# A decoder layer on one core: one merged order of thirteen instruction streams against another

## The diff under test

The generators, the waits, the buffers and the instructions of each step stay as they are; only the string changes. Both strings have each letter the same number of times. At the head, the new string takes both weight conversions and the four transposes and the first q/k/v product (qkv) of the first row before the first one-hot compare of e; in the old one a first decode chunk of 16 matmuls lies ahead of qkv. In the fifth line, the w steps between the last `x_copy` (whose transpose releases the reload of x1 from DRAM) and the first `x2` (which waits for that reload) lie further apart, with 19 e between them where the old string has 4. From the last z on both are alike.

```diff
@@ -49,18 +49,18 @@
 DOWN_PIECES = ((0, 4), (4, 8), (8, OC))
 
 MERGE = (
-    "AAweeAeeeeAeAAAAAAAeeeAAeAeeewAeeeeAAeeeAAmmAeeeeeeemmAmAmmmmwAAmeemeeAeemAmAeememmeemmAAmmeAeeeemeeeeeeeeeemm"
-    "eeeAmmeeeemeAmeeeeeeeeeeeemeAeeeememmeeeeemeeeeeemeemeemememeeemememmmemmeeeemweeeeeeeweweeeweeeeeeeeeeBwwwwBB"
-    "eewweeBewwBBBBBeBeeweeweeeeBeeeeBeeBeweeeweeBBwBewwBeneeBwwneeeeeeewwwwneeeeeewweeeeeeeeeweewneeeeeeeewwwwenee"
-    "eeeeeeBBnwwwwwwwenwwnwwBnBneeeewneweBeeeeeeeeeeBewBennnwwnwwwwnBeBneeeeewneewweeeeeeeeeweneeeeneeeeweeBweeeeee"
-    "wweeeeeewewBwnwwewwnBewewwnnewneeeeennweexeBneeeeeneneeeneeewneeeeneenwweeeeneenewwwenewwwwwnnnxnwwwwnnnwwwxwf"
-    "xxxfffxfxfxxffxCCxfxfCfffCfCCCCCCfCxxCxfffCCffxCfxxfCCofffxooCxfoCxxfxxxxfoxofxxxoxfxxfxCxxxoCffxxxxfxxCffxxox"
-    "xxxoxxoooCxxxxxfCxfofoxoffoxfoCxCxfCfoCoxCfoxfoCxffffooxfxfxxxxoxyCfffofxxoxfxfxffxxxofoooxxxofooxoxoxfoxxfoxf"
-    "fxxoxfoxxofooyoyyfyfxyffyDyfyffyyyfyDfDyyDyDDyDDDDDyffDfDyyDDfffDyDggggygypgypyyypgypyypgyDDgpyypyyggpyygpDgyD"
-    "gDgppgygDDyypypgyyggggpgypyyDgyygyypDpDypyyyyyygpDgpDggyggypggpgyyggggppygggygygyypggyggDyypygggpygpDpgypgyygp"
-    "gpgggggpyyyyyygpgppgggggpypyyyzpygpypgygpyygpgygypyygggggzggyzzggzgzzzzhhhzzzzzzhzhhhhhzhhzhhhzhhhhhhzhzhzhhzh"
-    "zhzhhhzzhzzhzzhzhzzzhhzhzhhhzzzhzzzhhhhzzzzzhzzhhzhzhhzzzzzhhhhhzzhhzhhhzzhhzhzzzhzzhhzzhzzhhzzzzzzhzzhzhzzzzh"
-    "hhhzhhhzzzzzhzzzhzhhiiiiiiiiiiiiiiiiiiiiiiiiiiiiiiiiiiiiiiiiiiiiiiiiiiiiiiiiiiiiiiiiiiiiiiiiiiiiiiiiiii")
+    "AAAeAAeAAAAAAwAAAeeAeeeeeAeAAeeAAmeemeeAeemememmemmAmAAmAemeeeeAeemmmemmAmemAAmeeemeememeAeeeeeeAememeeememmee"
+    "eeeeeeAeeeeeAeemeeeeeemmmeeeememmemeeemmeeeeemeeeeeeeeemmeeeemwmweeemmeeeeeeemeeweeeweeweeeeweeeeeeBwewweeeeBe"
+    "BweeeeeeweweeeeeeeeeweeBeeewBBBBBwBBeeeweeBBeeeeewBwewBeBBeewwnewenwBeeneeweenweweweeeBneenwewwwwnwBnwenwwBBne"
+    "eeeBeBnwBenewwnwwewwnewwwnwBBewnweennwnewweweeeeeewneeeeeeeweeeeeweeeBneeeeneeBeewwnwnwwneneneeeeeeeeeewewwwee"
+    "eeewwweewBeeeeeewBewweeeneeewewneeeeeweeeennweeeeneeeeeeeeexnwewneeweenwweeeenneeeweewewwnewnwenwwnwwxxnwwwnnx"
+    "fffxxffffCxfxCCxfxffffxxxxCCxCfCCCxCfCxffxCfCxCfCfxffxCCfxxffffffxfxxxoxxooxCxfCxxxoxoxofxxfCxxxxxxxfxooCoxCxx"
+    "xoffxxxxxoffxxoxfxfxffffCfxxfxoCfffxCfoxxxxxfoxxxoxfoxxxoCCxxxoxoxxxfxffxCfoCfoxfffffffxfofofxxxooCfxxCffooyoo"
+    "ffxxoofxoofoooyyooooofofoyfyyfffDyyDyyDfffyDDDyyyDgyDDDDggyggyggyyyyDgggDggDygDyygyggyDygyDgggggggDypyygyDgyyg"
+    "ygyggpyDyygypygyyygygDyyypgggygyyppgyggppyggyypypgpyygypgpygyygDyDypgDgyyypDgggDpggygggpggyggypyypyypyyyygppyD"
+    "ggyygygyygyppgyDyDDggpgpypgDggyypyyppgyyppzpgpgppgzppppyppppgzzzgzggzzzhzhzzzhhhzhhhzzhhhhzhhhzhhhhhzzhhhhhhzz"
+    "zhzzhzzhhhhzzzzhhhhzzzzhhzzzhhzhhzzzhzzzzhzzhhzhhzhzzzzzzhzhhhhzhzzhhhhzzhhhhzzzzhzzhzzzhzhhzzzzhhhhzzzhzzzzzz"
+    "zzhhhhhhzzhzzzzhzzhhiiiiiiiiiiiiiiiiiiiiiiiiiiiiiiiiiiiiiiiiiiiiiiiiiiiiiiiiiiiiiiiiiiiiiiiiiiiiiiiiiii")
 
 
 def prepare_steps(b):
```

## What the kernel has to compute

```python
x = x + attn(layernorm(x))       # q,k,v = x@W.T+b, 16 and 8 heads of 32; rotary; per token:
                                 #   feats = [sin(p), cos(p)] of p = (x/|x|) @ R.T, for q and k
                                 #   kv = einsum('bhsf,bhsd->bsfd', kp, v)
                                 #   out = einsum('bhsf,bsfd->bhsd', qp, kv); out @ Wo.T + bo
x = x + expert(layernorm(x), side, ctx)
                                 # two int8-style products: columns smoothed by sqrt(max|x|/max|w|),
                                 #   rows rounded to 127 steps, a = silu(gate)*up between them
x = x + ffn(layernorm(x))        # w = lut[idx], 16 values; (silu(x@Wg.T) * (x@Wu.T)) @ Wd.T,
                                 #   512 -> 1376 -> 512
```

## The kernel as it stood

| | before |
|---|---|
| median of 3 runs | 825.49 us |
| the profiled execution's own time | 821.43 us |
| its span | 819.6 us |
| PE (TensorE matmul) busy | 751.3 us, 92% |
| DVE / ACT / POOL busy | 491.7 / 328.1 / 179.2 us |
| chain that ended last: PE | 64% |
| longest group of waits of PE | 28.4 us in 11 waits, decode matmuls for DVE's one-hots |

### One profiled run, no edit

How to read it: one execution, slowest core, us unless ns; L and a number is a source line. 1 busy time by engine, 2 the same in 40 slices (tenths; PEclk the granted TensorE clock), 3 DMA queues, 4 the chain that set the end, 5 groups by cost and what they waited for, 6 DMA issues and landing times.

```text
span 819.6 us, 13208 instructions
## 1 busy us (share of the span) xinstructions
PE 751.3 (92%) x5472; PEld 376.9 (46%) x5472; DVE 491.7 (60%) x915; ACT 328.1 (40%) x514; POOL 179.2 (22%) x123
## 2 busy tenths in 40 slices
PE   1879889889898799999999999999999999999988
PEld 0434343435344355455554545455544555444443
DVE  4747866897688785786775754765633746421111
ACT  3544774858459445243441233343212333112200
POOL 1063300031132002434320033441101212002210
PEclk9899999999999899999999999999999999999999
DMA  9533243523225143111108311101234010400011
GB/s 284 165 83 86 68 102 111 172 63 104 80 63 145 43 142 124 58 43 36 58 10 282 111 31 40 40 14 53 90 90 128 1 52 31 150 26 1 1 45 59
DMA packets 71067, 67.34 MB, mean 82 GB/s; under 512 B 22682, under 2 KB 47771, under 8 KB 71007
## 3 DMA queue, kind: packets, MB, share of 16 engines
q1 hardware_dynamic: 71006, 66.49, 26.7%
HBM read 51.80 MB, written 14.68 MB: 81 GB/s over the span
## 4 chain that ended last, share of the span: by engine, by line
PE 64%; DVE 10%; issue 9%; ACT 6%; DMA 6%; POOL 4%; SPq 1%; POOLq 0%; DVEq 0%; ACTq 0%
PE cb L889 32%; PE fb L889 14%; DVE dec L736 3%; POOL rn L512 2%; PE qb L1009 2%; PE qb L1027 2%; PE cb L922 2%; PE cb L910 2%; PE fb L955 2%; DMA xa<-xperm 2%; PE fb L962 1%; PE fb L971 1%; ACT onehot_src L581 1%; PE qb L994 1%; DMA hT<-x_dram 1%
## 5 line engine op out<-in xcount | busy, mean ns | idle before, releaser
L512 POOL TENSOR_TENSOR rn<-rn,mhalf 128x24 f32<-128x24 f32 x16 | 72.0, 4502 | 187.0 <-DVE rn L755 187.0
L889 PE MATMUL cb<-down,hT 128*128 128x512 f16 (+1 forms) x462 | 103.0, 379 | 2.7 <-POOL hT L528 2.7
L910 PE MATMUL cb<-dec 128*128 128x512 f16 x264 | 71.2, 396 | 30.3 <-DVE dec L736 28.4
L736 DVE TENSOR_SCALAR dec<-onehot_src 128x1024 f16<-128x1024 f16 x264 | 93.6, 426 | 8.1 <-PE cb L922 5.1
L889 PE MATMUL cb<-x3T,gate_h 128*128 128x512 f16 (+1 forms) x312 | 92.8, 379 | 2.8 <-DVE x3T L864 1.9
L889 PE MATMUL cb<-x3T,up_h 128*128 128x512 f16 (+1 forms) x312 | 92.9, 379 | 0.0
L528 POOL TENSOR_TENSOR hT<-sil,hT 128x512 f16<-128x512 f32 (+1 forms) x44 | 52.1, 1184 | 180.6 <-ACT hT L565 180.6
L889 PE MATMUL fb<-wqkv_h,xnT 128*128 128x512 f16 x256 | 83.9, 390 | 0.0
L889 PEld LDWEIGHTS cb<-down,hT 128*128 128x128 f16 (+1 forms) x462 | 45.0, 98 | 55.3 <-POOL hT L528 3.2
L922 PE MATMUL cb<-dec 128*128 128x512 f16 x264 | 66.8, 394 | 0.5 <-ACT down L593 0.5
L869 DVE TENSOR_TENSOR sil<-sil,cb 128x512 f32<-128x512 f32 (+1 forms) x39 | 26.7, 685 | 60.6 <-PE cb L889 60.5
(11 more groups left out here) (161 smaller groups left out, 1214.2 us busy)
## 6 DMA issues: line engine op xcount, KB each, us to landing
sil<-gidx SPq DMA_DIRECT2D x20, 256.0 KB, 3.9
dec<-uidx SPq DMA_DIRECT2D x20, 256.0 KB, 3.9
xa<-xperm SPq DMA_DIRECT2D x16, 256.0 KB, 4.5
xa<-xnat SPq DMA_DIRECT2D x4, 1024.0 KB, 5.0
x_dram<-xa SPq DMA_DIRECT2D x16, 256.0 KB, 3.6
sil<-x_dram SPq DMA_DIRECT2D x16, 256.0 KB, 2.8
out<-sil SPq DMA_DIRECT2D x16, 256.0 KB, 2.0
dec<-sideT SPq DMA_DIRECT2D x3, 1024.0 KB, 6.8
```

Source lines behind the costliest of these rows:

```text
L512: nc.gpsimd.tensor_tensor(rn[:], rn[:], mhalf[:], ALU.pow).then_inc(rn_ready, 1)
L736: last = V.tensor_scalar(onehots[:, g % RING, v, :], onehot_src[:, b % 2, :], float(2 * (2 * m + v)), None, ALU.is_equal)
L889: last = T.matmul(dst, a, b, start=start and n == 1, stop=stop and n == total)
L910: last = T.matmul(cb[:, 0, :], table[:, 2 * m + v, :], onehots[:, g % RING, v, 0:DEC], start=m + v == 0, stop=2 * m + v == PAIRS - 1)
```

## Forecast, written ahead of the run

The prediction took PE to bound the kernel, busy in 751.3 of 819.6 us. Head +1.5, reload -6 and elsewhere +1.5 sum to -3 us, giving 822 us, range 812 to 834.

## On the chip

The edit saved 1.0% of the run time.

The new order takes 815.04 us (median of 6 runs, 813.79 to 818.26) where the old one takes 824.06 us (6 runs, 821.37 to 827.31). The ratio is 0.9895, 95% interval 0.9863 to 0.9927: 1% faster.

A forecast was written before the change was run, and what follows sets the result against it.

The forecast's parts named there:

- That PE has the time and only its gaps can change: Whole kernel: PE busy 751.3 of 819.6 us; a new order can only open or close 68 us of idle time.
- The head loses 1 to 2 us: Head: qkv starts about 2 us earlier, but 16 matmuls, about 3.8 us, are still owed; loss 1 to 2 us.
- The reload wins 5 to 7 us: Reload of x1: 19 decode steps, not 4, close most of a 6 us gap and win back about 2 us of clock.
- The 1 to 2 us lost elsewhere: Rest of the first 320 us, about 40 us of small gaps: moved decode steps missing as filling, 1 to 2 us lost.

## Review

### Why the prediction was right in direction and too small in size

The forecast was 822 us, faster by 3 us, within 812 to 834 us; measured were 815.04 us, 9 us faster. It said that the head loses 1 to 2 us, that decode steps laid across the reload of x1 in the first row's second quantized product win 5 to 7 us, and that 1 to 2 us are lost elsewhere because those steps are missing there. That is a head of +1.5 us and a rest of -4.5 us; measured were +2.8 us and about -11 us.

**The main cause of the measured outcome** is that the new order keeps PE supplied, with decode matmuls and with the second row's, while the first row's quantized products run. From the first transpose of these products (`peaks_T`) to the first feed-forward matmul (the first gate) the same PE work took 168.0 us in the old order and 157.5 us in the new one, with PE idle 21.6 and 13.8 us. Three of PE's waits for the chain of the products itself, 6.5 us in all, went, and its waits for the one-hots of the decode fell from 8.0 to 5.7 us. Before and behind that stretch nothing was won. With the first 200 steps in the old order and all others in the new one the kernel took 812.2 us, 1.3% less than the old order; the other way round it took 0.3% more.

**That PE has the time and only its gaps can change: right.** PE was busy for 751.3 us before and 748.7 us after, and behind the first gate both kernels took the same time, 510.4 and 510.3 us.

**The head loses 1 to 2 us: right in sign, too small.** The first q/k/v product starts 1.6 us earlier (28.1 us against 29.7 us; 2 us were forecast), but without the decode chunk PE stands for 9.0 us ahead of it. With the first 200 steps in the new order alone the kernel took 0.34% more, 2.8 us, and the first `peaks_T` comes on average 2.6 us later with the new head than with the old one.

**The reload wins 5 to 7 us: the mechanism was seen, its price was too high and its cause was read too narrowly.** In the old order DVE waited 3.54 us for the reload and PE stood 4.44 us for one-hots behind it. Taking the reload out won 3.3 us in the old order (0.4%) and nothing clear of noise in the new one, which is 1.0% faster than the old order without the reload and 1.05% with it; the new order's trace has no wait of DVE for it. But moving back 12 of the 16 decode steps that the new order has in that window (between the step that releases the reload and the first that uses x1) cost about 0.8%, 7 us, twice the price of the reload, and DVE then waited only 1.1 us for it. PE stood 4.37 us in a place where DVE had four steps of its own in a row, 3.6 us in all, and the decode matmuls that the new order has beside them had been issued before. What the steps fill is not the wait for one DMA but any place where PE's next step needs something of DVE that DVE can't make yet. The forecast counted all decode steps alike, and counted 19 where there are 16; eight of these are one-hots, and the old order's 4 have none. That 5 to 7 us were forecast for the window and that 7 us are lost when it is emptied is in part luck: from the second product to the first gate the new order was only 2.4 us shorter in all (75.8 against 78.2 us), which is within the scatter of single traces.

**The 1 to 2 us lost elsewhere: this step failed.** The decode steps were expected to be missing wherever they had been taken from. In the new order nothing was missing on balance. From the first `peaks_T` to the second product, where the forecast had a small loss, PE was idle for 6.3 us instead of 11.7 us, and the stretch was 8.1 us shorter (81.7 against 89.8 us; 2.6 us of that is less busy time of PE, since partly other steps were issued in it). With the first 200 steps of the two orders exchanged it was the same, 83.0 against 91.6 us. It had 77 decode steps and not 100, but 46 steps of the second row's preparation and attention and not 40. The forecast took decode steps as the only filling, and the other streams' steps can fill too. That it was these steps that closed the gaps is read from the traces and was not tried by itself.

That a loss of this kind exists was shown by a change that moved nothing else in the old order: 15 decode steps moved into the window of the old order, taken from right behind it, made the kernel 6 us slower (830.6 us), with a new gap of 4.02 us in the place that they had left. And the old order with as many decode steps ahead of each step of the quantized products as in the new order, but spread evenly, took 863.5 us. So the gain belongs to the whole arrangement from the first product to the first gate: with the new order up to the end of the first product alone the kernel gained 0.2%, with the new order from there on alone 0.3%, with both 1.3%.

**The clock** was a small part: from the first `peaks_T` to the first gate the granted clock was 0.97 before and 0.98 after. After the old order's 4.44 us gap it was 0.63 in 272 to 280 us, between its levels of 1.2 and 2.4 GHz, and the new order had no such stretch there (1.00 in 260 to 280 us). But the new order had 0.61 in 20 to 30 us, ahead of and in its first product, where the old one had 0.93. The Trainium skill ("TensorE: Matmul & The Clock Gate", section "HAM oscillation — how this bites in real kernels") tells to avoid long gaps of PE for the sake of the clock; here the two agree, with a gap of 4.44 us ahead of the one and of 8.97 us around the other. The trace after also shows a lower clock behind shorter gaps: 0.71 in 252 to 256 us, behind gaps of 1.80 and 2.26 us.

**What stays open** is how the rest of the 11 us behind step 200 divides. Moving 12 decode steps out of the window costs 7 us in the new order; a reserve of decode steps carried over from the first product is argued and not shown, and of the two half orders the first did not bring what it forecast. The order of the second row's steps, a rival for the gain in the first product's stretch, was not tried by itself. And 2.2 us of the 9.0 us between the medians are not in the two traces, of which there is one for each kernel.

### What to carry to other kernels

When one merged order rules all engines, read the filling stream through the engine that feeds it: a matmul that needs nothing of a late load still waits when its operand is made behind that load's user. Look for the stretches in which the feeding engine has waits or other work in a row, and lay beside them matmuls whose operands were made before, or other streams' work. Count the steps by what they give each engine and not by their letter. Filling taken from the neighbouring steps only moves the gap, so price a local move together with the place that it empties; and don't expect halves of a good order to bring half the gain.

### What was not expected of the hardware

The start of the kernel is nearly the same for either kind of first work: PE's first matmul came at 14.8 us with decode first and at 15.7 us with the transposes first. With one chunk of 16 decode matmuls taken out of the head PE then stood 9.0 us instead of 3.3 us, with a granted clock of 0.61 in 20 to 30 us. And a kernel with the same 5,472 matmuls went from 812 to 863 us by the order of its steps alone; in the slowest order the granted clock from the first `peaks_T` to the first gate was 0.90, and PE's busy time there was 158.0 us where the fastest order had 144.9 us for the same matmuls.
